# A conditioned transformer block on one core: another order of the lead-in, and the second shift's and scale's products ahead of the first batch's second pass

### What does this kernel compute?

```
ada = silu(cond) @ w_ada + b_ada
shift_a, scale_a, gate_a, shift_f, scale_f, gate_f = split(ada, 6)
x = x + gate_a * attn(ln(x) * (1 + scale_a) + shift_a)      # softmax(q k^T / 3) v, then w_proj
h = ln(x) * (1 + scale_f) + shift_f
out = x + gate_f * (gelu(h @ w_fc1 + b_fc1) @ w_fc2 + b_fc2)
```

### What was edited?

The load of the first two batches of x is issued ahead of the condition's. One warm-up product of ten is left out. A memset of the row of ones in `hg` goes from the head of VectorE's list to the end of unit 0. In the lead-in the keys of batch 1 (`first_chunk(1, 2, C_K, ...)`) come after the fourth heads' scores of batch 0 rather than before them. The maxima of batch 0 are turned ahead of batch 1's first pass, and added on VectorE ahead of batch 1's row maxima. The products for the feed-forward half's shift and scale leave unit 1: they stand after batch 1's first pass, in bank 2, and the second pass of batch 0, which writes bank 2 as well, waits for ScalarE's two copies of them.

```diff
--- before.py
+++ after.py
@@ -254,8 +254,8 @@
                 sp.dma_start(bl[f][:, :, :], bass.AP(tensor=src.tensor, offset=src.offset,
                              ap=[[0, P], [1, B * 2 * LEFT]])).then_inc(bl_in[f], 16)
 
+            x_load(0)
             sp.dma_start(cs[:, :, :], cond).then_inc(cond_in, 16)
-            x_load(0)
             sp.dma_start(wm[:, C_K:C_Q], w_main[:, C_K:C_Q]).then_inc(wk_in, 16)
             sp.wait_ge(wf_zero, 1)
             sp.dma_start(wf[0:2 * LEFT, :], w_few).then_inc(wf_in, 16)
@@ -608,6 +608,10 @@
             act.wait_ge(gates_done, 1)
             nc.scalar.activation(gate_r[:, :], bank(1)[0:B, 0:2 * D], ACT.Copy).then_inc(gates_copied, 1)
             left_rows_copy(1, bank(1)[0:B, 416:416 + 2 * LEFT])
+            act.wait_ge(f1_mod_done, 1)
+            for q in range(2):
+                nc.scalar.activation(mod[:, 2 + q, :], bank(2)[:, q * B:(q + 1) * B], ACT.Copy, bias=float(q))\
+                    .then_inc(mod_ready, 1)
             weight_casts(2)
             exponents(0)
             keys_copy(1)
@@ -633,12 +637,6 @@
                     act.wait_ge(f1_done, c + 2)
                     nc.scalar.activation(hg[:, 0, c:c + 2, :].rearrange("p c t -> p (c t)"), bank(5),
                                          ACT.Copy).then_inc(raw_copied, 1)
-                if u == 1:
-                    act.wait_ge(f1_mod_done, 1)
-                    for q in range(2):
-                        nc.scalar.activation(mod[:, 2 + q, :], bank(7)[:, q * B:(q + 1) * B], ACT.Copy, bias=float(q))\
-                            .then_inc(mod_ready, 1)
-                    act.wait_ge(mod_ready, 6)
                 if is_batch(u - 1):
                     attended_copy(u - 1)
                 G = turn_group(u)
@@ -672,7 +670,6 @@
             nc.vector.memset(hlf[:, :], 0.0).then_inc(hlf_zero, 1)
             dve.wait_ge(hlf_zero, 1)
             nc.vector.memset(hlf[0:2 * LEFT, :], 1.0).then_inc(hlf_zero, 1)
-            nc.vector.memset(hg[96:97, :, NCH - 1, :], 1.0).then_inc(set_by_dve, 1)
 
             dve.wait_ge(silu_exp, 1)
             nc.vector.tensor_scalar(cr[:, :, :], ce[:, :, :], 1.0, None, ALU.add).then_inc(silu_step, 1)
@@ -804,7 +801,8 @@
             dve.wait_ge(ones_set, 6)
             row_maxima(0, (None, lambda: mask_first(1, bank(5))))
             statistics(2)
-            row_maxima(1, (lambda: add_maxima(0), None))
+            add_maxima(0)
+            row_maxima(1)
             dve.wait_ge(k_done, 1)
             nc.vector.tensor_tensor(km[:, 1, :, :], bank(4)[:, None, 0:GT].to_broadcast([P, PACK, GT]),
                                     few[:, 2:2 + PACK, None].to_broadcast([P, PACK, GT]), ALU.mult).then_inc(km1_ready, 1)
@@ -852,6 +850,8 @@
                 if turn_group(u) is not None and u < B - 3:
 
                     left_over()
+                if u == 0:
+                    nc.vector.memset(hg[96:97, :, NCH - 1, :], 1.0).then_inc(set_by_dve, 1)
                 if u == 2:
                     statistics(5)
             dve.wait_ge(gates_in[2], 16)
@@ -904,7 +904,7 @@
                 return mm
 
             pe.wait_ge(warm_set, 1)
-            keep_warm(10)
+            keep_warm(9)
             pe.wait_ge(silu_ready, 3)
             pe.wait_ge(wa_in[0], 16)
             for q in range(2):
@@ -1034,8 +1034,6 @@
             first_chunk(0, 1, C_B, bank(6)[:, 0:N], b0_done)
 
             def fourth_of_first():
-
-                first_chunk(1, 2, C_K, bank(5)[:, 0:N], k0_done)
                 pe.wait_ge(both0_copied, 1)
                 pe.wait_ge(fourth_keys, 1)
 
@@ -1045,6 +1043,7 @@
             pe.wait_ge(ht_ready, GB)
             pe.wait_ge(hlf_ready, GB)
             scores_q(0, fourth_of_first)
+            first_chunk(1, 2, C_K, bank(5)[:, 0:N], k0_done)
             first_chunk(1, 2, C_Q, bank(7)[:, 0:N], q0_done)
             first_chunk(1, 2, C_B, bank(6)[:, 0:N], b0_done)
             pe.wait_ge(xn_ready, 2)
@@ -1061,14 +1060,18 @@
             pe.wait_ge(km0_ready, 2)
             pe.wait_ge(q0_copied, 2)
             pe.wait_ge(both0_copied, 2)
-            scores_q(1)
             pe.wait_ge(max_ready, 3)
             turn_maxima(0)
+            scores_q(1)
+            for q in range(2):
+                mm = ada_product(bank(2)[:, q * B:(q + 1) * B], (3 + q) * D, P)
+            mm.then_inc(f1_mod_done, 1)
             pe.wait_ge(qa_ready, 1)
             pe.wait_ge(ht_ready, 2 * GB)
             pe.wait_ge(hlf_ready, 2 * GB)
             pe.wait_ge(gates_copied, 1)
             pe.wait_ge(rows_ready, 4)
+            pe.wait_ge(mod_ready, 6)
             scores_k(0)
             pe.wait_ge(max_ready, 4)
             first_chunk(2, 4, C_K, bank(4)[:, 0:GT], k_done)
@@ -1078,7 +1081,6 @@
             pe.wait_ge(ex_ready, 1)
             turn_maxima(1)
             first_chunk(2, 4, C_Q, bank(6)[:, 0:GT], q_done)
-            pe.wait_ge(set_by_dve, 1)
             pe.wait_ge(ones_set, 6)
             pe.wait_ge(ex_ready, 2)
             turn(2, bank(1)[:, 0:GT], bank(1)[0:LROWS, GT:GT + GT // 2].bitcast(BF16))
@@ -1104,8 +1106,6 @@
                         pe.wait_ge(raw_copied, early_chunks(u - 1) + 1)
                     elif q_group(u - 1) is None and k_group(u - 1) is None and is_batch(u - 1):
                         pe.wait_ge(ot_copied, u)
-                    if u == 2:
-                        pe.wait_ge(mod_ready, 6)
                     if u > 0:
                         pe.wait_ge(qa_ready, b)
                     scores_q(b)
@@ -1158,11 +1158,6 @@
                     after_maxima(u, 2)
                     for i in range(2):
                         hidden(0, 2 * early_chunks(u) + i)
-                if u == 1:
-                    after_maxima(u, 3)
-                    for q in range(2):
-                        mm = ada_product(bank(7)[:, q * B:(q + 1) * B], (3 + q) * D, P)
-                    mm.then_inc(f1_mod_done, 1)
                 if is_batch(u - 2):
                     if u == 2:
                         pe.wait_ge(wp_in, 16)
```

### What does the profiler show before the change?

How to read it: one execution, slowest core, us unless ns; L and a number is a source line. 1 busy time by engine, 2 the same in 40 slices (tenths; PEclk the granted TensorE clock), 3 DMA queues, 4 the chain that set the end, 5 groups by cost and what they waited for, 6 DMA issues and landing times.

```text
span 151.4 us, 4962 instructions
## 1 busy us (share of the span) xinstructions
PE 145.8 (96%) x1942; PEld 117.2 (77%) x1942; DVE 96.6 (64%) x276; ACT 88.3 (58%) x209; POOL 85.8 (57%) x243
## 2 busy tenths in 40 slices
PE   7999799999999999999999999999999999999992
PEld 2666688778878887788887878877788988988882
DVE  6778788768868889888887986854352553111102
ACT  3157677676697468459557656758843562462250
POOL 7536850945786881872863856477659777412110
PEclk9999999999999999999999999999999999999999
DMA  4995252152130158100100000000001011110111
GB/s 100 217 243 161 76 157 76 24 164 82 27 80 17 29 140 174 29 7 0 31 2 13 19 4 0 6 0 4 0 0 41 4 39 39 43 41 0 39 39 39
DMA packets 12008, 8.35 MB, mean 55 GB/s; under 512 B 1145, under 2 KB 11186, under 8 KB 11986
## 3 DMA queue, kind: packets, MB, share of 16 engines
q1 hardware_dynamic: 11810, 7.86, 19.7%
q10 hardware_dynamic: 176, 0.18, 0.6%
HBM read 6.23 MB, written 1.20 MB: 49 GB/s over the span
## 4 chain that ended last, share of the span: by engine, by line
PE 90%; POOL 3%; ACT 2%; DVE 2%; issue 1%; POOLq 0%
PE upper L1263 13%; PE lower L953 10%; PE upper L962 9%; PE upper L939 8%; PE upper L929 6%; PE lower L1014 6%; PE upper L1014 6%; PE upper L896 3%; PE upper L969 3%; PE lower L990 3%; PE upper L1006 2%; PE upper L946 2%; PE lower L979 2%; PE lower L921 2%; PE lower L903 2%; PE upper L1007 2%
## 5 line engine op out<-in xcount | busy, mean ns | idle before, releaser
L545 ACT ACTIVATE ex<-lower 128x1024 f32<-128x1024 f32 x32 | 31.0, 1021 | 25.0 <-PE lower L953 25.0
L754 DVE TENSOR_REDUCE nm<-upper 128x4 f32<-128x512 f32 x30 | 19.4, 686 | 7.0 <-PE upper L946 7.0
L1263 PE MATMUL upper<-w,hg 128*128 128x144 f32 (+2 forms) x160 | 21.3, 286 | 0.0
L1263 PEld LDWEIGHTS upper<-w,hg 128*128 128x128 f32 (+2 forms) x160 | 20.2, 190 | 0.6
L399 POOL TENSOR_TENSOR km<-kt,few 128x768 f32<-128x768 f32 x6 | 8.8, 1469 | 17.0 <-ACT kt L567 17.0
L760 DVE TENSOR_REDUCE nm<-upper 128x8 f32<-128x1024 f32 x15 | 18.2, 1215 | 0.0
L594 ACT ACTIVATE hg<-lower 128x256 f32<-128x256 f32 (+1 forms) x21 | 7.9, 382 | 16.9 <-PE lower L1015 16.7
L962 PE MATMUL upper<-ex,vp 128*32 128x128 f32 x512 | 17.3, 276 | 0.0
L953 PE MATMUL lower<-qa,km 32*128 32x128 f32 x384 | 14.5, 278 | 0.8 <-DVE qa L768 0.8
L864 DVE TENSOR_TENSOR fr<-upper,gates 128x144 f32<-128x144 f32 x16 | 4.7, 306 | 16.3 <-PE upper L1263 16.2
L962 PEld LDWEIGHTS upper<-ex,vp 128*32 128x32 f32 x512 | 13.0, 109 | 2.1 <-issue 0.3
(11 more groups left out here) (163 smaller groups left out, 342.1 us busy)
## 6 DMA issues: line engine op xcount, KB each, us to landing
gates<-gate_d SPq DMA_DIRECT2D x1, 1152.0 KB, 7.6
out_x<-yo SPq DMA_DIRECT2D x7, 144.0 KB, 1.9
gates<-gate_d SPq DMA_DIRECT2D x1, 864.0 KB, 6.5
xs<-in_x SPq DMA_DIRECT2D x4, 144.0 KB, 4.1
xs<-in_x SPq DMA_DIRECT2D x2, 288.0 KB, 4.1
bl<-left_d SPq DMA_DIRECT2D x2, 256.0 KB, 3.4
qt<-kt SPq DMA_DIRECT2D x6, 64.0 KB
k<-kt SPq DMA_DIRECT2D x24, 9.0 KB
```

Of the source, the lines that this page charges most:

```text
L545: nc.scalar.activation(ex[:, b % 2, 2 * i:2 * i + 2, :], lower[:, 2 * i:2 * i + 2, :], ACT.Exp, scale=SCALE).then_inc(ex_ready, 1)
L754: nc.vector.tensor_reduce(nm[:, r, TILE * j + MROW:TILE * j + MROW + 4], src[:, j, :].rearrange("p (h m) -> p h m", h=4), AX.X, ALU.max, n ...
L1263: mm = nc.tensor.matmul(bank(6 + b)[:, 0:D], hg[0:n, g % 2, c, b * N:(b + 1) * N], w2[0:n, c, :], start=(c == 0), stop=(c == NCH - 1))
```

### What were the times without the change?

| | before |
|---|---|
| time, median of three runs | 153.64 us |
| profiled execution, its own time | 153.5 us |
| profiled execution, span | 151.4 us |
| TensorE busy | 145.8 us (96%) |
| VectorE, ScalarE, GpSimd busy | 96.6, 88.3, 85.8 us |
| chain that ended last: PE, POOL, ACT, DVE, issue | 90, 3, 2, 2, 1% |
| granted TensorE clock | 1.0 |

### Faster or slower?

The edit cost 1.1% of the run time.

The changed kernel takes 155.83 us, the median of five runs (154.26 to 158.56), against 153.64 us before (five runs, 153.27 to 155.47). The ratio is 1.0111, 95% interval 1.0084 to 1.0137: about 1.7 us slower. It leaves out the run of 158.56, as disturbed. The five runs are not alike. The profiled one took 154.26 us at a mean granted TensorE clock of 1.0. The other four took 155.20 to 158.56 us, each at a mean granted clock of 0.989.

A forecast was written before the change was run, and what follows sets the result against it. The prediction took TensorE to bound the kernel almost everywhere. To 153.64 us it added 0.45 for the later second pass and 0.05 for the lead-in: about 154.1 us, between 153.3 and 154.8.

The forecast's parts named there:

- The condition's landing: Lead-in: the condition's load, issued 0.47 us later behind 144 KB of x, lands between 2.9 and 4.2 us instead of 2.4.
- What is absorbed: Before the first weight product: about 0.8 us of the condition's lateness is hidden by the slow addition and the tenth warm-up.
- The lead-in: Start, up to the weight products: one warm-up less gives up to 0.4 us, late condition costs; net loss zero to 0.1.
- The bound of 0.5 us: Before the first weight product: a late condition takes up to 0.5 us.
- The second pass: Ahead of the first second pass: maxima hidden, products and copies in their place; 1.5 us after the scores instead of 1.05, 0.45 later.
- Nothing comes back at 30 us: Where the products left, TensorE waits for POOL's rows anyway (idle 0.27 us before 32.14), so the 0.45 us stay to the end.
- The sum: Whole kernel: 153.64 + 0.45 + 0.05, about 154.1 us; slower by over 0.2% given a chance of 0.45.

### Why was the prediction wrong?

The forecast was 154.1 us, between 153.3 and 154.8; the median was 155.83 us. Two steps failed: the lead-in was put at almost no loss, and the clock of TensorE was put at nothing, without a reason given. The second is the larger, and it is the main cause of the measured outcome: **in most executions TensorE's clock fell to half for a stretch**. With x loaded ahead of the condition the condition lands late, and TensorE stands idle for 0.51 us between its dense warm-up products and the thin weight products of the condition. In eight of eleven executions of the changed kernel the granted clock is at half, 1.2 GHz for 2.4, for a stretch; in a profiled one that is from about 9 to 12 us, where the first key and query products run. One such stretch costs 1.30 us (2.90 us in place of 1.60 for the same products).

The runs that show it each changed one thing. With the condition's load put first again the changed kernel took 153.91 us, and the half clock was on record in one of twelve executions. With only x put first in the kernel before, the median was 155.13 us, and it was in four of ten. With two more warm-up products in the idle time, and the condition as late as ever, it came in one of six, and the median was 154.73 us. With two warm-up products less in the kernel before, and the condition in time, it came in four of six; in 38 executions of the kernel before it never came on record.

Point by point ("undisturbed" is an execution without a recorded half clock, in the lowest group of its kernel):

- *The condition's landing.* It was said to land between 2.9 and 4.2 us. It landed at 4.19 (issued at 1.23, 2.96 us), at the late end: right as a range. The Trainium skill (DMA: Bandwidth & Descriptors, section Queues, rings and completion order) says that each DMA engine consumes the descriptors of one ring in order. The trace is in line with it, as the 10 KB took 3.0 us behind 144 KB of x and 1.7 us ahead of them.
- *What is absorbed.* The prediction had 0.8 us of the lateness hidden, by an addition that took 0.74 us beside a memset on POOL and by the tenth warm-up product. More was: the landing moved by 1.8 us (2.4 to 4.19) and the first weight product by 0.41 (5.16 to 5.57), so 1.4 us went. The addition, begun after the memset's end, did take 0.18 us. ScalarE's table load, which ended at 2.70, had held up the exponent of the condition by 0.3 us more. The Trainium skill (SBUF — State Buffer, section Who interferes with whom) says that VectorE's two-port modes, which an operation of this kind can enter, and GpSimd lock each other out of a shared pair of ports for a whole instruction. The two durations agree: beside the memset, which ended at 3.80, the addition ended at 3.83.
- *The lead-in, a term mis-sized.* It was put at zero to 0.1 us of loss, as if the warm-up left out would pay for the rest; the sum used 0.05. It measured 0.48 us (7.96 to 8.44). The step that failed is the middle taken between a gain of 0.4 and a loss of 0.5: a warm-up left out gains nothing when the condition lands at 4.2, so the two could not offset. Even with the condition first the same nine warm-ups gave 7.91, a gain of 0.05. The bound of 0.5 us was met by luck: a landing 1.8 us later, less the 0.8 that was taken as hidden, would have been 1.0.
- *The second pass.* The maxima were to be hidden, and the pass to come 0.45 us later for the products and copies put ahead of it. Measured: 0.51 us, relative to the first product on modulated tokens. Between the scores and the pass it is 1.43 us in place of 1.06, by products of 1.01 and copies of 0.27 us; the transpose of the maxima ahead of the scores took 0.27 us and not 0.1. With the products put back in unit 1 the undisturbed kernel took 153.07 and 153.38 us in place of 154.26 and 154.47, and this stretch was, by an estimate from its profile, 1.1 us shorter.
- *Nothing comes back at 30 us.* Right: the turn that waits for POOL starts 1.01 us later, and TensorE's idle time ahead of it grew from 0.27 to 0.83 us. Some 0.13 us came back in the last part (0.88 us at the end).
- *The sum.* With the lead-in and the second pass at their measured size it gives 153.64 + 0.48 + 0.51, less the 0.13 given back: 154.5 us, and the undisturbed executions took 154.26 and 154.47. The 1.3 us from there to the median are what one stretch of half clock costs. The forecast took idle time at its length and the clock for 1.0 in every execution; this is the step that put the measured time outside the range.

The Trainium skill (TensorE: Matmul & The Clock Gate, Part 1) has a hardware monitor gate the clock by how busy TensorE has been, at 1.2 or 2.4 GHz, with the switch at another point in each run. The runs agree in both: one kernel shows executions with and without the stretch, and in three profiled executions of kernels with x first it began at about 8.0, 8.3 and 8.9 us.

What stays open: whether the idle time itself counts or the number of dense products ahead of the thin ones. In the kernel before, ten warm-ups with 0.54 us idle brought the half clock in four of ten executions, and eight with 0.11 us idle by the profile in four of six. In the changed kernel nine with none, the condition first, brought it in one of twelve. Two warm-ups more fill the idle time and add dense products at once. Runs of a few executions do not part these.

Open, too, is what made some executions of nearly every kernel 1.5 us longer or more with a clock of 1.0 on record. It does not look independent of the change: executions of 155.9 us or more with a mean clock of 0.998 or above came in nine of 33 of the three kernels with x first and an idle time, in one of six with eight warm-ups, and in four of the 50 with the condition first and nine or ten. In the one that was profiled, of the kernel with eight warm-ups, TensorE ran at half rate from the start to some point between 11.9 and 13.3 us; for the others this is only argued. The one of 158.56 us, at 0.989, is 2.6 us above the next one with that mean, and no trace tells why.

### What carries over to other kernels?

A product that only keeps TensorE busy can be worth more than its own time: here a load order that left TensorE 0.5 us of idle time in the first microseconds cost 1.3 us by half clock a few microseconds later, in most executions, and two warm-up products in that idle time removed it in five of six. So count what a reordered load does to TensorE's idle time before the pipeline fills, and look at the granted clock of many executions, not at one profile. Work moved into a gap has to be shorter than the gap with its copies and hand-overs: 1.07 us of products and 0.26 us of copies in an idle time of 0.83 us moved the stage by 0.5 us, although the wait that had filled the gap was gone, and the place they left was waiting for another engine anyway.

### What did the runs show of the hardware that was not expected?

- The granted clock on record can be 1.00 while the products run at half rate: with eight warm-ups 20 weight products took 2.66 us, against 1.42 in the kernel before, at 1.00 in both. In the kernel before, too, ten warm-up products of 512 columns took 4.29 us, 0.43 each, while two of the same further on took 0.43 together, with 1.00 in the column for both. In these traces the durations show the level at the start of an execution, and the column shows falls after it.
- The half clock is a matter of the single execution: the same changed kernel took 154.26 us in one and 155.20, 155.83 and 155.88 us in three others of the first five.
